# Parameters loaded early, weights in larger pieces, and the last token block routed in two halves

**Profile.** The page is one execution under the profiler, slowest core; times in us unless marked ns, Lnnn a source line. Parts: engine busy times, 40 slices in busy tenths (PEclk is TensorE's granted clock), DMA queues, the critical chain, the costliest instruction groups (busy, mean ns, idle before and its releaser), DMA issues. The chain is left out here.

```text
span 1323.5 us, 23828 instructions
## 1 busy us (share of the span) xinstructions
PE 992.4 (75%) x6644; PEld 836.3 (63%) x6645; DVE 859.4 (65%) x2742; ACT 655.5 (50%) x1400; POOL 565.3 (43%) x731
## 2 busy tenths in 40 slices
PE   9837842876767766768587354079999999999997
PEld 7827831554545654646466243068888888888886
DVE  7716612575587888988875752346666667666675
ACT  3427730347758768676865332134444444444443
POOL 3310000111231466666565667535555555555554
PEclk9978975997778888787887655579999999999999
DMA  9997965690001010000000001011111111111110
GB/s 267 213 256 150 254 170 108 145 226 19 21 20 49 20 42 23 26 16 29 16 20 26 16 28 34 32 43 45 43 37 49 47 49 47 47 49 47 47 38 2
DMA packets 122844, 93.12 MB, mean 70 GB/s; under 512 B 10760, under 2 KB 111476, under 8 KB 122001
## 3 DMA queue, kind: packets, MB, share of 16 engines
q1 hardware_dynamic: 91505, 62.01, 20.1%
q0 software_dynamic: 9088, 17.33, 4.0%
q10 hardware_dynamic: 22176, 12.86, 3.9%
HBM read 55.61 MB, written 38.39 MB: 71 GB/s over the span
## 5 line engine op out<-in xcount | busy, mean ns | idle before, releaser
L1668 POOL DMA_INDIRECT out_dram<-res,index x156 | 155.9, 1000 | 217.6 <-DVE res L1751 189.3
L1798 ACT ACTIVATE sil<-ps_h 128x512 f32<-128x512 f32 x156 | 93.2, 597 | 253.9 <-PE ps_h L1850 252.3
L1716 DVE TENSOR_TENSOR act_rows<-ps_h,sil 128x512 f32<-128x512 f32 x156 | 107.9, 692 | 133.1 <-ACT sil L1798 133.0
L1869 PE MATMUL ps_y<-r_raw,aT 128*128 x1248 | 164.9, 275 | 0.0
L155 POOL DMA_INDIRECT slots<-x_sb,r_pos x128 | 131.4, 1026 | 54.2 <-issue 33.1
L1869 PEld LDWEIGHTS ps_y<-r_raw,aT 128*128 128x128 f32 x1248 | 151.6, 192 | 0.1
L1848 PE MATMUL ps_h<-wp,uTh 128*128 x312 | 137.6, 441 | 1.6 <-DVE uTl L1710 1.6
L1849 PE MATMUL ps_h<-wp,uTh 128*128 x312 | 124.7, 400 | 0.0
L1850 PE MATMUL ps_h<-wp,uTl 128*128 x312 | 123.2, 395 | 0.0
L1039 PE MATMUL ps_q<-wqkv,zT 128*128 128x256 f32 x256 | 115.7, 544 | 0.0
L1151 POOL TENSOR_TENSOR x_sb<-x_sb,sy 128x256 f32<-128x256 f32 x64 | 44.1, 689 | 139.8 <-ACT sy L1287 139.6
(11 more groups left out here) (238 smaller groups left out, 2462.3 us busy)
## 6 DMA issues: line engine op xcount, KB each, us to landing
slots<-zero SPq DMA_DIRECT2D x4, 2652.0 KB, 23.3
pay<-slots SPq DMA_DIRECT2D x39, 272.0 KB, 2.8
wc<-in_L_conv_w1r SPq DMA_DIRECT2D x8, 512.0 KB, 12.3
wc<-in_L_conv_w1i SPq DMA_DIRECT2D x8, 512.0 KB, 13.2
wc<-in_L_conv_w2r SPq DMA_DIRECT2D x8, 512.0 KB, 13.0
wc<-in_L_conv_w2i SPq DMA_DIRECT2D x8, 512.0 KB, 11.9
coefficients<-c ACTq DMA_DIRECT2D x4, 1024.0 KB, 9.2
coefc<-coefficients ACTq DMA_DIRECT2D x16, 256.0 KB, 5.9
```

What stands on the lines that cost most here:

```text
L1668: nc.gpsimd.indirect_dma_start(out_rows, bass.IndirectOffsetOnAxis(at, 0), res[:, m % RES, :], None, bounds_check=TOKENS - 1, oob_is_err=F ...
L1716: nc.vector.tensor_tensor(act_rows[:, k], ps_h[:, k, :, DFF:], sil[:, k], ALU.mult).then_inc(s_act, 1)
L1798: nc.scalar.activation(sil[:, k], ps_h[:, k, :, 0:DFF], ACT.Silu).then_inc(s_sil, 1)
L1869: ins = nc.tensor.matmul(dst, aT[:, k, (2 * e + h) * P:(2 * e + h + 1) * P], raw[:, 4 + h, col], start=(h == 0), stop=(h == 1))
```

**Starting point.**

- median of 3 runs: 1327.29 us (1326.75 to 1327.62)
- profiled execution: 1325.27 us, span 1323.5 us
- TensorE busy: 992.4 us (75%)
- VectorE busy: 859.4 us (65%)
- ScalarE busy: 655.5 us (50%)
- GpSimd busy: 565.3 us (43%)
- 200 to 240 us: TensorE busy 16.50 us, DMA share 0.40
- 860 to 1323 us: TensorE busy 446.82 of 463 us
- gin<-mixed, 256 KB each, issue to landing: 14.5 us
- wc loads, 512 KB each, issue to landing: 11.9 to 13.2 us by kind

**Reference program.**

```python
x = x + _L0_conv_ref(_ln_c(x), w1r, w1i, w2r, w2i)        # spherical transform, mixing by mode, inverse
t = _to_tokens(x)
t = t + _L0_ffn_ref(_ln_t(t))                             # nibble shifts on marked tokens
x = _from_tokens(t, x)
x = x + _L1_conv_ref(_ln_c(x), lin_w, lin_b, bn_g, bn_b, bn_m, bn_v)   # spiking attention
t = _to_tokens(x)
t = t + _L1_ffn_ref(_ln_t(t), Wg, bg, W1, b1, W2, b2)     # mixture of experts, 2 of 8
return _from_tokens(t, x)

# _L0_conv_ref, the mixing: complex, 32 x 32 channels for each of 2 x 32 x 32 modes
top = jnp.einsum('bixy,ioxy->boxy', x_ft[:, :, :M1, :M2], w1)
bot = jnp.einsum('bixy,ioxy->boxy', x_ft[:, :, -M1:, :M2], w2)
# _L1_conv_ref: the four parameters of the norm are (4, 128) each, as is the bias
y = (y - m) * (g * jax.lax.rsqrt(var + BN_EPS)) + b
# _L1_ffn_ref, the routing
logits = jnp.einsum('bsd,de->bse', x, Wg) + bg
topk_vals, topk_idx = jax.lax.top_k(logits, K)
topk_w = jax.nn.softmax(topk_vals, axis=-1)
```

**Modification.**

- The coefficients of the last two quarters are copied into the part of the Fourier result that has been used up, and no copy waits for a store.
- The mixing weights come in 4 pieces of 8 degrees in a ring of two 4 MB slots (1 KB runs in place of 512 bytes); TensorE starts the first half of a chunk when the blocks of its first two degrees are built.
- The five norm parameters are loaded in the first stage as 20 rows and turned by one transpose on TensorE; before, five loads of 4-byte elements stood ahead of the weight matrix on ScalarE's queue.
- The last token block is routed as two units of 8 tiles (four batches each); the first is woven into the last iteration, and other routing steps of that iteration move to other batches.

```diff
-WS = 4
+LW = 8
+WS = 2
+HALF = NT // 2
+UNITS = [(v, 0, NT) for v in range(NP2 - 1)] + [(NP2 - 1, 0, HALF), (NP2 - 1, HALF, NT)]
+WHOLE = NP2 - 1
...
+                    for n, name in enumerate(("lin_b", "bn_g", "bn_b", "bn_m", "bn_v")):
+                        sp.dma_start(par_rows[4 * n:4 * n + 4, :], t[f"L1_conv_{name}"]).then_inc(s_par, 16)
                     for n in range(WS):
                         load_w(sp, n)
...
+                    def quarter(q):
+                        if q < 2:
+                            return c1[:, q]
+                        done = f_sb[:, (q - 2) * MQ:(q - 1) * MQ].rearrange("p m q r b -> p (m q r b)")
+                        return done.rearrange("p (ih m f) -> p ih m f", ih=HP, m=MQ)
...
-                        if 2 * m2 % MQ == 0 and 2 * m2 >= 2 * MQ:
-                            act.wait_ge(s_cw[k], 16)
...
-                    for n in range(NCH):
-                        if n + WS < NCH:
-                            sp.wait_ge(s_mm, n + 1)
-                            load_w(sp, n + WS)
+                    for c in range(WS, L2 // LW):
+                        sp.wait_ge(s_mm, (c - WS + 1) * (LW // LQ))
+                        load_w(sp, c)
...
-                        ins.then_inc(s_sd, 1)
+                            if l % 2:
+                                ins.then_inc(s_sd, 1)
...
                     for n in range(NCH):
-                        pe.wait_ge(s_w[n % WS], n // WS * 64 + 64)
-                        pe.wait_ge(s_sd, n + 1)
-                        pe.wait_ge(s_sa, n + 1)
+                        c = n * LQ // LW
+                        pe.wait_ge(s_w[c % WS], c // WS * 64 + 64)
+                        pe.wait_ge(s_sd, 2 * n + 1)
+                        pe.wait_ge(s_sa, 2 * n + 1)
                         need(pe, s_ed, n)
                         half_mixed(n, 0).then_inc(s_mh, 1)
+                        pe.wait_ge(s_sd, 2 * n + 2)
+                        pe.wait_ge(s_sa, 2 * n + 2)
                         need(pe, s_ea, n)
                         half_mixed(n, 1).then_inc(s_mm, 1)
...
-                dve.wait_ge(s_load, 96)
                 nc.vector.memset(bias[:, :], 0.0)
                 nc.vector.memset(ones[:, :, :], 0.0)
+                dve.wait_ge(s_pt, 1)
+                chain.link(nc.vector.tensor_copy(par[:, :, :].rearrange("p n i -> p (n i)"), ps_p[:, :]))
...
+                dve.wait_ge(s_load, 16)
                 for i in range(4):
                     ins = nc.vector.tensor_scalar(lw[:, i, :], lw[:, i, :], col[:, 1, i:i + 1], 0.5, ALU.mult, ALU.mult)
...
-                for n, name in enumerate(("lin_b", "bn_g", "bn_b", "bn_m", "bn_v")):
-                    with nc.allow_non_contiguous_dma(reason="512 parameters, once"):
-                        act.dma_start(par[:, n, :], t[f"L1_conv_{name}"].rearrange("i d -> d i")).then_inc(s_load, 16)
                 act.dma_start(lw[:, :, :], t["L1_conv_lin_w"].rearrange("i d c -> d i c")).then_inc(s_load, 16)
...
+                pe.wait_ge(s_par, 80)
+                nc.tensor.transpose(ps_p[:, :], par_rows[:, :], ident[0:20, 0:20]).then_inc(s_pt, 1)
                 pe.wait_ge(s_scaled, 1)
...
# VectorE, last iteration of the attention and behind it
+                    if b == 1:
+                        route_place(dve, WHOLE - 2)
+                    if b == 5:
+                        route_stats(dve, WHOLE)
+                    if b == 6:
+                        route_scale(dve, WHOLE)
+                    if b == 7:
+                        route_choose(dve, WHOLE - 1)
...
-                route_stats(dve, NP2 - 1)
-                route_start(dve, NP2 - 2)
-                route_place(dve, NP2 - 2)
-                route_scale(dve, NP2 - 1)
-                route_choose(dve, NP2 - 1)
-                route_start(dve, NP2 - 1)
-                route_place(dve, NP2 - 1)
+                route_start(dve, WHOLE - 1)
+                route_place(dve, WHOLE - 1)
+                route_stats(dve, WHOLE + 1)
+                route_choose(dve, WHOLE)
+                route_scale(dve, WHOLE + 1)
+                route_start(dve, WHOLE)
+                route_place(dve, WHOLE)
+                route_choose(dve, WHOLE + 1)
+                route_start(dve, WHOLE + 1)
+                route_place(dve, WHOLE + 1)
...
# GpSimd, behind the last iteration
-                scatter(pool, NP2 - 3, 13, NT)
                 add_output(pool, NP2 - 1, LAST)
-                route_deviation(pool, NP2 - 1)
-                gap_of(pool, NP2 - 2)
-                pay(pool, NP2 - 2)
-                scatter(pool, NP2 - 2, 0, NT)
-                gap_of(pool, NP2 - 1)
-                pay(pool, NP2 - 1)
+                gap_of(pool, WHOLE - 1)
+                pay(pool, WHOLE - 1)
+                route_deviation(pool, WHOLE + 1)
+                scatter(pool, WHOLE - 1, 0, NT)
+                gap_of(pool, WHOLE)
+                pay(pool, WHOLE)
...
# the experts' stage
-                pool.wait_ge(routing.s_placed, v + 1)
+                pool.wait_ge(routing.s_placed, len(UNITS))
                 for q in range(NT):
                     routing.scatter(nc, slots, x_sb, v, q)
```

More of the change, by code:

```diff
@@ L122, in build @@
         routing = Routing(sb, sem)
-        mixed = spectral_conv(nc, t, sb, pb, sem, x_sb, ident, minus_half, x_view, routing)
+        par_rows = sb("par_rows", [5 * 4, C])
+        s_par = sem("norm_parameters_loaded")
+        mixed = spectral_conv(nc, t, sb, pb, sem, x_sb, ident, minus_half, x_view, routing, par_rows, s_par)
         routing.allocate(sb)
         with ExitStack() as a:
-            weights = synthesis_and_weights(nc, t, sb, pb, sem, ident, minus_half, a, mixed, slots, routing)
+            weights = synthesis_and_weights(nc, t, sb, pb, sem, ident, minus_half, a, mixed, par_rows, s_par, routing)
             opcode_and_spikes(nc, t, sb, pb, sem, x_sb, ident, minus_half, weights, slots, routing)
@@ L196, in inverse_deviation, with spectral_conv @@
     return nc.gpsimd.tensor_tensor(tmp[:, 3, :], tmp[:, 2, :], minus_half[:, 0:tmp.shape[2]], ALU.pow)
-def spectral_conv(nc, t, sb, pb, sem, x_sb, ident, minus_half, x_view, routing):
+def spectral_conv(nc, t, sb, pb, sem, x_sb, ident, minus_half, x_view, routing, par_rows, s_par):
     spectral_w = [t["L0_conv_w1r"], t["L0_conv_w1i"], t["L0_conv_w2r"], t["L0_conv_w2i"]]
@@ L208, in spectral_conv @@
     with ExitStack() as both:
-        wc = sb("wc", [P, WS, O, LQ, M], at=both)
+        wc = sb("wc", [P, WS, O, LW, M], at=both)
         s_w = [sem(f"mix_weights_{k}") for k in range(WS)]
-        w_view = [w.rearrange("i o (k l) m -> k i o (l m)", l=LQ) for w in spectral_w]
+        w_view = [w.rearrange("i o (k l) m -> k i o (l m)", l=LW) for w in spectral_w]
         def load_w(eng, chunk):
@@ L533, in split3, with synthesis_and_weights @@
     return nc.vector.tensor_tensor(parts[2], rest, parts[1], ALU.subtract)
-def synthesis_and_weights(nc, t, sb, pb, sem, ident, minus_half, keep, mixed, slots, routing):
+def synthesis_and_weights(nc, t, sb, pb, sem, ident, minus_half, keep, mixed, par_rows, s_par, routing):
     wqkv = sb("wqkv", [P, 3 * C], at=keep)
@@ L738, in opcode_and_spikes, with route_bank, ps_log, ps_rank @@
         shares = sb("shares", [P, 2, 2, NT], at=a)
-        ps_log, ps_rank = ps_t[:, 1, 0:NT * E], ps_t[:, 1, 0:(NT + 1) * PAIRS]
+        def route_bank(v):
+            return ps_t[:, 0 if v == WHOLE else 1]
+        def ps_log(v):
+            w, q0, q1 = UNITS[v]
+            return route_bank(v)[:, 0:(q1 - q0) * E]
+        def ps_rank(v):
+            w, q0, q1 = UNITS[v]
+            return route_bank(v)[:, 0:(q1 - q0 + 1) * PAIRS]
+        def turn_bank(v, g):
+            return ps_t[:, g % 2, :] if v < WHOLE else ps_q[:, g % 2, :]
+        def picks(v):
+            return chosen if v < WHOLE else chosen_half[:, v - WHOLE]
         s_ct = sem("c_transposed")
@@ L932, in route_choose @@
             dve.wait_ge(s_lg, v + 1)
[L933 to L944, removed]
+            need(dve, s_paid, min(v, WHOLE))
@@ new lines, in route_choose, with largest @@
+            w, q0, q1 = UNITS[v]
+            qs, n = slice(q0, q1), q1 - q0
+            wide = lambda x: x.unsqueeze(2).broadcast_to([P, n, E])
+            chain.link(nc.vector.tensor_tensor(lg[:, qs, :], ps_log(v).rearrange("p (q e) -> p q e", e=E),
+                                               bg[:, :].unsqueeze(1).broadcast_to([P, n, E]), ALU.add))
+            def largest(k):
+                val = top[:, k, qs]
+                chain.link(nc.vector.tensor_reduce(val, lg[:, qs, :], AXX, ALU.max))
+                chain.link(nc.vector.tensor_tensor(low[:, qs, :], lg[:, qs, :], wide(val), ALU.is_lt))
+                chain.link(nc.vector.scalar_tensor_tensor(low[:, qs, :], low[:, qs, :], float(E), num[:, qs, :], ALU.mult, ALU.add))
+                chain.link(nc.vector.tensor_reduce(lead[:, k, qs], low[:, qs, :], AXX, ALU.min))
```

(116 more changed lines are left out.)

84 lines of the change are left out of this document (46 added, 38 removed).

**Forecast.** No one engine was taken to bound the kernel, most engines waiting for one chain; gains of 6 + 3 + 18 + 6 - 3 = 30 us, all on the path, gave 1298 us, 8 times in 10 between 1286 and 1311.

**After the run.** New time over old: 0.9968, so close to no change.

The changed kernel takes 1322.38 us (median of 20 runs, 1313.92 to 1327.08) against 1325.09 us for the kernel before on the same chips (median of 20, 1317.07 to 1329.35). The ratio is 0.9968, 95% interval 0.9953 to 0.9984: a gain of about 4 us, where 29 us were forecast. Within one kernel the shorter executions are mostly those in which TensorE was granted the higher clock (of the changed kernel, 1313.92 us at a mean of 0.853 of full speed and 1327.08 us at 0.842), so part of what two medians differ by can come from the clock.

What follows compares the result with a forecast made beforehand.

Steps and rivals of the forecast that it cites:

- The parameters early: Synthesis: parameters loaded in the first phase, weight matrix issued first on ScalarE's queue, start when its data lands; 18 us gained.
- The mixing: Mixing: first and last chunks gain from starting after half the blocks, against coarser, later weight loads; 3 us net gained.
- starvation by coarse pieces: Mixing: coarser weight loads starve TensorE, extra routing stretches the last eight attention steps, synthesis still waits; 1332 us, slower 0.02.
- The coefficient stores: Analysis: spent Fourier buffer removes ScalarE's 9.66 us wait for an earlier store; 6 us gained, as stores share busy queues.
- The end of the routing: Last token block: splitting moves half its serial work before 784 us; 6 us gained, less 3 us in last attention steps.
- the loss of 3: Last attention steps: routing work now put into them costs 3 us.

**Why the prediction was wrong.**

**The cause in one sentence.** The change holds one large gain and two losses: with the parameters loaded early and nothing else the kernel took 1308.89 us, 17 us less than the kernel before beside it (ratio 0.9869); with the coarse weight pieces and nothing else 1341.03 us (ratio 1.0109); with the split of the last block and nothing else 1330.58 us (ratio 1.0043). These three ratios add up to 3 us slower; the changed kernel is 4 us faster (ratio 0.9968), and the 7 us between are what the earlier start on half chunks and the copies into the Fourier buffer hide of the second: the changed kernel begins the synthesis 7.1 us earlier than the one with the coarse pieces alone. I forecast 1298 us in a range of 1286 to 1311; the faster side was right, the size was not.

**The parameters early: right.** I said that the synthesis waits for the last of six small loads, not for its own data, and put 18 us on it. The stage went from 57.9 to 41.5 us, and 16 to 17 us is what it is worth. Alone in the kernel before it shortened the stage as much (41.45 us) and the kernel by 17 us. One detail was off: I expected the start of the synthesis to be set by the landing of the mixed coefficients. The attention's weight matrix still gates it (it lands at 212.34 us, and the first synthesis matmul comes at 216.04).

**The mixing: wrong, and the largest miss.** I counted a gain of 3 us net and named starvation by coarse pieces only as the way to a slower time. The stage became 7.7 us longer (101.1 us against 93.4). The weights of this stage keep the DMA engines full from 117 to 171 us in either kernel (a busy share of 1.05 to 1.17 as the profile counts it, 234 to 251 GB/s), so the last data arrives at about 171 us in both. What differs is how much matmul work is left when it arrives: one chunk of 9.04 us before, two chunks of 17.19 us after. I weighed only the size and the lateness of the requests, and did not ask what has to be computed behind the last landing. With the fine pieces put back in the changed kernel the synthesis begins 10.6 us earlier and the kernel takes 1313.61 us. Of these 10.6 us 7.9 lie in the mixing and 2.7 in the analysis, 1.7 of them ahead of its first store, where profiles of kernels with the same pieces differ as much. With fine pieces asked for just as late as the coarse ones the mixing still takes 4.6 us less (96.50 us against 101.10); so of the 7.9 us the wait for a whole piece costs 4.6 and the late request 3.3. The gain at the first chunk was real (TensorE starts at 100.83 us in place of 103.90) and was lost at the first weight stop.

**The coefficient stores: too large, and eaten by the coarse pieces.** I took 6 us of the 9.66 us wait as won. In the changed kernel the wait turned into held issues: the store instructions take 4.98 and 4.38 us on ScalarE's queue, and the mixing begins at 93.54 us in place of 93.78. Two things are in this. Of the 9.66 us, 3.88 were the held issue of the second store already, which another buffer can't remove. And the coarse pieces, which I priced in the mixing alone, cost time here: alone they made the copies stop for 14.26 us, and the mixing began at 97.76 us (why, no run shows: the bytes asked for ahead are the same). Against that the new buffers win 4.2 us; with fine pieces they let the mixing begin at 90.83 and 91.24 us, 1 to 3 us ahead of the three kernels with fine pieces and the old buffers (92.12 to 93.78). The DMA engines are full from 58 to 88 us before and after the change (share 1.13 and 1.14), mostly with 8 MB of weights asked for ahead. With only the first 4 MB asked for there, the issues take 0.37 us, the mixing begins at 80.86 us, and the kernel takes 1315.28 us. The wait for a store was the sign of a full queue, and dropping the wait left the queue full.

**The end of the routing: the loss was right, the gain had the wrong sign.** I counted 3 us lost for the routing work put into the last attention steps and 6 us gained behind them. The loss came: the last eight steps take 48.14 us against 45.67 (in every kernel with the split 48.14 to 48.84, in every one without it 44.94 to 45.67). The gain did not: from the last addition to the final scatters it is 56.20 us against 53.34 before, and 54.8 us in the changed kernel with its last block routed whole. With nothing changed but the split the kernel took 1330.58 us against 1326.33. I followed VectorE's chain (its places are written at 831.09 us before and 814.59 us after, both in the profiles), but that chain does not end this stage. In each of the nine kernels profiled the final scatters start 10.16 us behind GpSimd's last instruction, whether VectorE stands idle for 4.6 us there or for 13.8. GpSimd's own program is what counts: deviation, shares, sixteen scatters at 1.26 us each, shares again. The split puts the second half's deviation ahead of the sixteen scatters, and that deviation waits for VectorE (7.98 us in the changed kernel), so they start later after the last addition, not earlier: 19.2 us against 16.7.

**The sum.** Of 6 + 3 + 18 + 6 - 3 us the 18 and the loss of 3 came true. By the stages of the two profiles the gains are 0.2 us (analysis), -7.7 (mixing), 16.4 (synthesis), -2.5 (last eight steps of the attention) and -2.9 (from there to the final scatters). That is about 3.5 us, near the 4 us of the ratio; the other 5 us by which the spans of the two profiles differ lie in the rest of the attention and in the experts, where nothing was changed.

**What stays open.** In the changed kernel, with the block routed whole, the median fell by 8 us (1322.38 to 1314.22), of which the traces show 4.5 us (3.1 in the last eight steps, 1.4 behind them). The attention's length differs by up to 10 us from one profile to the next, so single traces can't say where the rest is. Nor did any run take apart the half chunks and the Fourier buffer.

**What to carry to other kernels.**

When a stage is held by a stream of data, its end is the last landing plus the work that may only start then; make the last piece small, and judge a piece size by that before its transfer efficiency. A wait for a transfer in full queues mostly comes back as a held issue when it gets another buffer: ask what fills the queues, and put it off. Before an engine's chain is shortened, see which engine's last instruction the stage boundary follows; an off-path step that is placed ahead of ready work on the engine that does end the stage makes it longer.

**What the runs showed of the hardware.**

- A DMA's issue instruction is held when the queues are full: 0.37 us for a 1 MB store when they are not, 4.38 to 4.98 us behind 8 MB of weight loads; 0.43 us for a 256 KB load that is first on its queue, 14.25 us for the same load behind five loads of 512 4-byte elements, with the stage's other loads under way.
- Runs of 1 KB moved hardly faster than runs of 512 bytes: between 117 and 171 us 242 GB/s in the changed kernel, 240 in the kernel before, 236 and 237 in the changed kernel with fine pieces, with the DMA share over 1 in all.
- Behind a stage that ends with GpSimd's routing, GpSimd's next instruction came 10.16 us after its last one in all nine kernels; VectorE's came 4.6 to 13.8 us after its own, so the 10.16 us are not a wait for it. The row of the changed kernel:

```profile
828.71 1.68 POOL L161 DMA_INDIRECT slots<-x_sb,r_pos  x1 [10.16 <-POOLq L1345]
```

What GpSimd does in these 10 us no trace shows.
